# The last tile of a four-layer kernel: one ScalarE wait and one group of transposes change places

### What is the reference?

```python
def _mx_dequant(t):
    rows, feat = t.shape
    blocks = t.reshape(rows, feat // _BLOCK, _BLOCK)
    max_abs = jnp.max(jnp.abs(blocks), axis=-1)
    scales = jnp.maximum(max_abs / _FP8_MAX, _EPS)
    q = (blocks / scales[..., None]).astype(jnp.float8_e4m3fn).astype(jnp.float32)
    return (q * scales[..., None]).reshape(rows, feat)

def _mx_linear(x2d, w):
    return _mx_dequant(x2d) @ _mx_dequant(w).T
...
gate = _mx_linear(x2d, gate_w)
up = _mx_linear(x2d, up_w)
h = jax.nn.silu(gate) * up
out = _mx_linear(h, down_w)
...
x = x + out
```

### Which lines change?

In TensorE's program the transposes of tile 15's second half are issued after the first quarter of its output product (two of eight column blocks), not after the first half; the wait for the earlier tile's copy is the same count in both calls. In ScalarE's program the wait for tile 14's output product moves from before the absolute values of tile 15 to after them, ahead of the copies into hT_w. VectorE's program is unchanged.

```diff
-            for i in range(2):
-                js = range(i * J3 // 2, (i + 1) * J3 // 2)
+            def last_turn(i):
+
                 pe.wait_ge(S23.h_sb, 2 * TILES + i)
-                pe.wait_ge(S23.hT_sb, 2 * TILES - 1 + i)
-                for j in js:
+                pe.wait_ge(S23.hT_sb, 2 * TILES - 1)
+                for j in range(i * J3 // 2, (i + 1) * J3 // 2):
                     mm = turn(psH[:, j * P:(j + 1) * P], h_q[:, j * P:(j + 1) * P])
                 mm.then_inc(S23.hT_ps, 1)
-                pe.wait_ge(S23.hT_sb, 2 * TILES + i)
-                pe.wait_ge(S23.y_sb, 2 * TILES - 1)
+
+            def last_down(js):
                 for j in js:
                     mm = pe.matmul(psY[:, :], hT_w[:, j, :], L3[3](j, P)[0], start=(j == 0), stop=(j == J3 - 1))
+                return mm
+
+            last_turn(0)
+            pe.wait_ge(S23.hT_sb, 2 * TILES)
+            pe.wait_ge(S23.y_sb, 2 * TILES - 1)
+            last_down(range(0, J3 // 4))
+            last_turn(1)
+            last_down(range(J3 // 4, J3 // 2))
+            pe.wait_ge(S23.hT_sb, 2 * TILES + 1)
+            mm = last_down(range(J3 // 2, J3))
             mm.then_inc(S23.y_ps, 1)
...
             keep_hT(S23, 2 * TILES - 2, hT_w, F3)
-            act.wait_ge(S23.y_ps, 2 * TILES - 1)
             halves = [slice(i * F3 // 2, (i + 1) * F3 // 2) for i in range(2)]
             for i, c in enumerate(halves):
                 act.wait_ge(h_divided, 2 * TILES + i)
                 act.activation(h_m[:, c], q_b[:, c], ACT.Abs, scale=ROUND).then_inc(h_abs, 1)
+            act.wait_ge(S23.y_ps, 2 * TILES - 1)
             for i, c in enumerate(halves):
                 act.wait_ge(S23.hT_ps, 2 * TILES + i)
```

### What does the profiler show before the change?

How to read it: one execution, slowest core, us unless ns; L and a number is a source line. 1 busy time by engine, 2 the same in 40 slices (tenths; PEclk the granted TensorE clock), 3 DMA queues, 4 the chain that set the end, 5 groups by cost and what they waited for, 6 DMA issues and landing times.

```text
span 553.3 us, 7943 instructions
## 1 busy us (share of the span) xinstructions
PE 440.8 (80%) x1902; PEld 285.9 (52%) x1903; DVE 457.0 (83%) x788; ACT 233.3 (42%) x445; POOL 202.3 (37%) x228
## 2 busy tenths in 40 slices
PE   0778400699999999984386999996899999999984
PEld 0555300355665555652273767763456655656553
DVE  4999889399999999986766799778799979998963
ACT  5111511244454444433452445555358856623221
POOL 4532047577444444424717455567200010000000
PEclk9988755699999999997557899997999999999989
DMA  7995012222111111104797233320000000000000
GB/s 259 432 432 245 0 48 95 58 77 76 38 38 41 45 47 38 38 28 143 253 326 290 77 95 107 117 77 10 1 0 0 1 1 1 9 12 17 9 9 20
DMA packets 23012, 49.94 MB, mean 90 GB/s; under 512 B 3313, under 2 KB 16369, under 8 KB 22225
## 3 DMA queue, kind: packets, MB, share of 16 engines
q1 hardware_dynamic: 18048, 37.79, 18.5%
q0 software_dynamic: 3792, 10.88, 6.6%
q10 hardware_dynamic: 1152, 1.05, 0.6%
HBM read 37.39 MB, written 12.32 MB: 90 GB/s over the span
## 4 chain that ended last, share of the span: by engine, by line
PE 46%; DVE 27%; issue 12%; POOL 8%; DMA 2%; ACT 2%; DVEq 1%; SPq 0%; POOLq 0%; ACTq 0%
PE psA L610 14%; PE psB L610 12%; PE psY L610 12%; PE psH L558 5%; POOL slots L449 3%; DVE acc L1217 3%; DVE later L1203 2%; DVE spare L1243 2%; DVE both_b L1445 2%; DVE big L1418 2%; POOL ek L470 2%; PE psX L558 2%; POOL v_cb L470 2%; POOL slots L485 1%; DVE later L1234 1%
## 5 line engine op out<-in xcount | busy, mean ns | idle before, releaser
L610 PE MATMUL psA<-big,xgT 128*128 (+3 forms) x220 | 86.4, 505 | 1.7 <-ACT xgT L919 1.6
L610 PE MATMUL psB<-big,xgT 128*128 (+3 forms) x220 | 82.1, 484 | 0.0
L610 PE MATMUL psY<-big,hT_b 128*128 (+3 forms) x280 | 67.2, 380 | 2.0 <-ACT hT_b L934 1.2
L610 PEld LDWEIGHTS psB<-big,xgT 128*128 128x128 f32 (+1 forms) x220 | 36.9, 168 | 36.2 <-issue 26.2
L610 PEld LDWEIGHTS psY<-big,hT_b 128*128 128x128 f32 (+1 forms) x280 | 50.4, 191 | 8.3 <-issue 1.5
L919 ACT ACTIVATE xgT<-psX 128x256 f32<-128x256 f32 (+1 forms) x55 | 20.8, 378 | 75.5 <-PE psX L558 75.5
L610 PEld LDWEIGHTS psA<-big,xgT 128*128 128x128 f32 (+1 forms) x220 | 34.5, 172 | 25.3 <-issue 16.2
L427 POOL TENSOR_TENSOR acc<-acc,ratio 128x256 f32<-128x256 f32 x21 | 20.8, 989 | 62.9 <-DVE acc L1211 62.9
L1217 DVE RECIPROCAL acc<-acc 128x256 f32<-128x256 f32 x24 | 41.8, 1740 | 0.5 <-POOL acc L427 0.5
L541 POOL TENSOR_TENSOR v_cb<-ek,ratio (+1 forms) x16 | 12.6, 801 | 80.3 <-ACT ek L1157 77.4
L1211 DVE TENSOR_TENSOR_SCAN acc<-decay,later,spare 128x256 f32<-128x256 f32 x48 | 33.4, 738 | 4.4 <-ACT spare L903 1.9
(11 more groups left out here) (262 smaller groups left out, 1032.8 us busy)
## 6 DMA issues: line engine op xcount, KB each, us to landing
big<-w_in SPq DMA_DIRECT2D x3, 4096.0 KB, 32.2
big<-w_in SPq DMA_DIRECT2D x6, 704.0 KB, 9.9
xg<-slots SPq DMA_DIRECT2D x31, 128.0 KB, 2.0
slots<-r SPq DMA_DIRECT2D x3, 1024.0 KB, 10.1
spare<-w3q_in POOLq DMA_DIRECT2D x12, 256.0 KB, 3.0
ys<-y_b SPq DMA_DIRECT2D x23, 128.0 KB, 1.7
big<-w_in SPq DMA_DIRECT2D x3, 768.0 KB, 11.5
big<-w_in SPq DMA_DIRECT2D x6, 352.0 KB, 4.1
```

The lines of the kernel that those rows point to most:

```text
L610: mm = pe.matmul(ps, a, b, start=(i == 0), stop=(i == len(terms) - 1))
```

### What were the times without the change?

| what | value |
|---|---|
| median of three runs | 557.2 us (556.69 to 557.42) |
| the profiled execution's own time | 555.21 us |
| its span, first to last instruction | 553.3 us |
| TensorE matmuls busy | 440.8 us (80%) |
| VectorE busy | 457.0 us (83%) |
| ScalarE busy | 233.3 us (42%) |
| mean granted TensorE clock | 0.901 of full speed |

### Faster or slower?

Faster: a run takes 0.85% less time than it did.

| what | before | after |
|---|---|---|
| median | 556.95 us (4 runs, 555.88 to 557.42) | 551.86 us (4 runs, 551.3 to 552.6) |
| ratio of after to before | | 0.9915, 95% interval 0.9889 to 0.9942 |
| the profiled execution's own time, its span | 555.21, 553.3 us | 551.3, 549.4 us |

A forecast was written before the change was run, and what follows sets the result against it. The prediction took a chain across engines on the last tile as the bound: its end moves from 550.97 to 547.9 us, about 2.6 us from earlier rounding, the rest from transposes; 557.2 - 3.0 = 554.2 us, range 553.3 to 555.6.

The forecast's parts named there:

- the way: Whole kernel: faster by over 0.2%, chance 0.91; within 0.2%, chance 0.07; slower, chance 0.02.
- the main mechanism: Last tile: with ScalarE's wait moved, VectorE rounds under the product of the tile before, not after it; about 2.6 us.
- the earlier rounding: Last tile on VectorE: first half rounded from about 538.45 to 540.6 us, during the earlier tile's product; about 2.6 us gained.
- the order: Last tile on TensorE: second half's transposes go ahead of the output product's second quarter; the rest of the 3.0 us.
- the second half's copy goes under the second quarter: Last tile: the second quarter of the output product, ending at 545.5 us, hides ScalarE's copy.
- the last TensorE work: End of the last output product: second quarter to 545.5 us, then the last half, 2.01 us, to 547.5.
- the clock as a possible loss: TensorE's clock, granted at 0.56 during the earlier tile's product, can take back some of the gain.
- The strongest way to slower: TensorE stays near 1.2 GHz to the end, doubling 5.3 us of transposes and products: 559.5 us; slower had chance 0.02.

### Why was the prediction right about the way and wrong about the size?

The prediction was 554.2 us, with a range of 553.3 to 555.6; the kernel took 551.86 us. The way and the main mechanism held, the gain of 3.0 us was too small, and the range was too narrow for it.

**Main cause of the measured gain.** ScalarE's absolute values of the last tile stood behind a wait for the product of the tile before (5.50 us of waiting in the profile), and held VectorE's rounding back until that product was done: VectorE had divided both halves by 538.37 us and went on at 541.86. With only that wait moved, the kernel took 553.11 us against 556.24 (ratio 0.9948, 0.9934 to 0.9963), 3.1 of the 3.8 us that the whole change brought in the same comparison (552.43 us, ratio 0.9930). TensorE's new order alone took 555.4 us (ratio 0.9987, interval up to 1.0002), no gain clear of noise by itself; in the medians it is worth the 0.7 us between 553.11 and 552.43 us when it comes on top of the moved wait, where the intervals overlap too. The prediction had put 2.6 of its 3.0 us on the earlier rounding and the rest on the order, and these numbers are near that division.

**Held.** With the wait moved, ScalarE begins as soon as VectorE has divided the first half (536.14 us, 0.85 us behind the start of tile 14's product, as forecast; that product runs from 535.29 to 540.71), the product isn't shortened, VectorE stands at its addition till its end, the first half's transposes follow it at once, and the second half's copy goes under the second quarter.

**The term that was mis-sized: the last TensorE work.** For the second quarter and the last half of the last output product the prediction charged 1.0 and 2.01 us, 3.0 us, by the kernel before, where a half took 2.01. The profile shows each 256-column matmul as two instructions; these 12 took 2.69 us behind the transposes. In an unbroken row at full clock 16 of them take 3.45 us, 0.216 us each, as in this row of the kernel before (start us, us, what):

```profile
514.51 3.45 PE psY L610 x16
```

By that figure a group that starts behind a wait pays about 0.27 us once, whatever its size: 4 took 1.13 us, 8 took 1.99, 16 took 3.73. The 12 behind the transposes paid 0.1 us, and the prediction had charged one and a half times 0.27, 0.4 us. With under 0.1 us for VectorE's passes, which overlap by that much, this is the difference between the predicted end (547.9 against 550.97 us, 3.07 us) and the 3.45 us that the two profiles show for the same stretch. It is not what put the measured time outside the range: 557.2 - 3.45 = 553.75 us lies inside it.

**The step that failed: one fixed gain, from one start, with a clock that could only take some of it back.** The prediction took 3.0 us off a median of three runs, named the clock as a possible loss alone, and its lower bound left 0.9 us for everything else. Of the 2.3 us by which 551.86 lies below 554.2, 0.45 is the tail (3.45 and not 3.0 us), 0.25 the start (the median of before was 556.95 us with a fourth run), and 1.6 us of the measured gain are in neither tail of the pair of profiles. In the larger comparison on one chip (552.43 us in 6 runs against 556.24 in 23 of the kernel before) the start alone was 0.96 us lower than 557.2, and 0.36 us of the gain goes beyond 3.45.

The part that the tails can show is the clock's, and there the gain is a changing one. TensorE's granted clock falls to its lower level, 0.50 of full speed or 1.2 GHz, for about 3.4 us somewhere in the tail of five of eight profiles, for 6.8 us in a sixth, and what this costs depends on where it falls. The tail is counted from the start of VectorE's product of gate and up for the last tile to the end of the last addition; the product of tile 14 is the output product of the tile before the last; the unused matmuls are seven whose result nobody reads, put ahead of that product:

| kernel | TensorE's wait ahead of the first half's transposes | product of tile 14 | low clock behind that wait | tail |
|---|---|---|---|---|
| before | 2.90 us | 5.42 us | no | 17.56 us |
| before, one wait of TensorE less | 2.90 | 3.73 | yes, first half product 3.41 us, not 1.99 | 17.29 |
| TensorE's order alone | 2.90 | 3.73 | yes, first quarter 2.07 us, not 1.13 | 16.37 |
| before, with unused matmuls | 2.90 | 3.62 | yes, for 6.8 us | 19.08 |
| changed | none | 5.42 | no | 14.11 |
| changed, again | none | 5.42 | no | 14.11 |
| the wait alone | 1.02 | 3.72 | no | 14.05 |
| changed, with unused matmuls | 0.32 | 3.62 | no | 13.26 |

With the late rounding TensorE stands idle for 2.9 us, and in all three profiles in which the low stretch had not already fallen in the product, it came behind that wait, on the path to the end. With the early rounding the wait is 1.0 us or less, and none of four profiles shows a low clock behind it; and when it falls in the product of tile 14, half of it is hidden by the rounding that now runs beneath (14.11 against 13.26 us, 0.85 us for a product that took 1.7 us longer than its 3.73 at full clock). So the change is worth 3.45 us where both kernels meet the low clock in that product, 17.29 - 13.26 = 4.0 us where the kernel before meets it later and the changed one not at all, and 5.8 us in the pair with unused matmuls, some 0.7 us of which are those matmuls' own; the medians of that pair are 5.7 us apart. With the low clock taken out, the tail of before would be 17.56 - (5.42 - 3.73) = 15.9 us, and from the kernel with one wait less 17.29 - (3.41 - 1.99) = 15.9 us too, both estimates: against 13.26 us the change is then worth about 2.6 us. The 0.85 us between that and 3.45 are the clock's: a slow product costs the kernel before 1.69 us and the changed one 0.85. Eight profiles are few, and that the 2.9 us wait causes the later low stretch is an inference from these: where the product had run at full clock, the low stretch came behind the wait in three of three profiles with the 2.9 us wait and in none of two with the shorter one.

The Trainium skill, "TensorE: Matmul & The Clock Gate", section "Part 1: The HAM clock gate", says that recent activity of TensorE decides between a half and a full rate, and that the observation runs free of the kernel, so that one kernel has a different number of slow matmuls at its start from run to run. The traces agree, though in the tail and not at the start: the same product behind the same 1.11 us wait took 5.42 us in three profiles and 3.73 us in three others.

**The rest of the distance.** The measured 5.1 us rest on four runs a side, with an interval of 3.2 to 6.2 us; the comparison with 23 runs of the kernel before and 6 of the changed one gave 3.8 us (3.2 to 4.6). The work ahead of the tail isn't made faster: the tail began between 533.26 and 535.37 us in the four profiles with late rounding and between 532.95 and 535.20 us in the four with early rounding, and with one TensorE wait taken out of the kernel before, which makes its program as long as the changed one's, the ratio was 0.9995 (0.9985 to 1.0006). That start moves by over 2 us between executions, and the median of the kernel before was 556.24 us on one chip and 557.69 on another; the prediction's range held nothing for it. How the 1.3 us between 3.8 and 5.1 divide between the clock's luck, this spread and the chip isn't settled: the gain was 3.8 us on the one chip, and 5.7 us on the other in the pair with unused matmuls, where the changed kernel was not run without them.

**The strongest way to slower** was a low clock from the product of tile 14 to the end, 559.5 us. None of the four profiles with early rounding shows a low clock behind that product; the long stretch came in a kernel with late rounding, and with TensorE's new order alone, rounding late, a low stretch of usual length fell there too.

### What carries over to other kernels?

In a tail where engines take turns, look at the first wait of each in-order engine and ask whether the work right behind it needs it: here one wait in the wrong place held ScalarE for 5.50 us and VectorE for 3.5. When a change closes a TensorE wait, price the low clock that may follow the wait as well as the wait, and as a range, from several profiles. Price a split group of matmuls by their time in an unbroken row plus one start behind a wait (about 0.27 us here). Take the start of a forecast from more than three runs, or let the range hold the kernel's own spread between executions.

### What did the runs show of the hardware?

- The same output product (eight matmuls of 256 columns), behind the same wait of 1.11 us, took 5.42 us with a granted clock of 0.5 for 3.4 us of it or 3.73 us at 1.00, from one execution to the next.
- A low stretch lasted about 3.4 us in five profiles, but 6.8 us (543.1 to 549.9 us) in one with a 2.9 us wait ahead of it and short waits in it.
- A 256-column fp32 matmul shows as two instructions, each 0.216 us in an unbroken row at full clock (16 in 3.45 us), so an unused one costs 0.43 us. A group behind a wait takes about 0.27 us more, once.
- The kernel before differed by 1.45 us in its median between two chips (556.24 and 557.69 us), and from 554.65 to 558.9 us over those 36 runs, with mean granted clocks from 0.896 to 0.908.
